# Layer 1 experts over rows sent to 128 blocks by owner, with routing by groups of four tiles

### Which function is being tuned?

```python
logits = x @ classifier_weight.T                          # 2048 x 40
scores = softmax(logits)
_, topk_idx = top_k(scores + e_score_correction_bias, 6)
topk_w = take_along_axis(scores, topk_idx, axis=1) * 2.5
w_full = zeros((T, 40)).at[arange(T)[:, None], topk_idx].add(topk_w)
out = x * w_full[:, 32:].sum(axis=-1, keepdims=True)
for e in range(32):
    gate, up = split(x @ Wgu[e].T, 2, axis=-1)            # 128 columns each
    out += w_full[:, e:e + 1] * (silu(gate) * up @ Wd[e].T)
```

### Which lines change?

`route` and `silu_experts` of layer 1 are replaced by `dispatch` and `silu_blocks`. `dispatch` normalises, chooses, counts and places group by group. Each expert gets blocks of 128 rows as they fill up, 128 blocks in all. GpSimd scatters the normalised rows to their places in device memory while the next group is worked on. All 32 experts' weights are loaded and split in this stage and stay in the array. `silu_blocks` takes the 128 blocks in 64 pairs: it loads a pair's rows, turns and splits them, multiplies by the weights of the two owners, turns the hidden values, multiplies again and stores the rows. GpSimd fetches each row's six results back, and VectorE adds them. The buffer of rows is zeroed from the first context attention on, in eight pieces.

```diff
-def silu_experts(nc, K, xs, M, w_dram, NR, I):      # whole function, shown above
+NB1 = (NT * TOP1 * P - NR1) // P + NR1 + 1           # 128 blocks of 128 rows
+def dispatch(nc, K, xs, R, M, w_dram):
+        @block.sync
+            for e in range(NR):
+                if e >= 3:
+                    sp.wait_ge(M["s"]["w_lo"], e - 2)
+                sp.dma_start(stage[:, e % 3, :], w_dram[e]).then_inc(w_in[e % 3], 16)
+        @block.gpsimd
...
+            for g in range(NG):
+                if g + 1 < NG:
+                    norm_pool(pool, S, Bs[(g + 1) % 2], K, g + 1)
+                pool.wait_ge(S["placed"], g + 1)
+                for t in range(TG):
+                    for c in range(TOP):
+                        pool.indirect_dma_start(
+                            out=M["sent"], out_offset=bass.IndirectOffsetOnAxis(ap=M["place"][:, g * TG + t, c:c + 1], axis=0),
+                            in_=Bs[g % 2]["xn"][:, t, :], in_offset=None, bounds_check=ROWS - 1,
+                            oob_is_err=False).then_inc(scattered[g], 16)
...
+        @block.vector
...
+            def picks(g):
+                if g >= 2:
+                    dve.wait_ge(scattered[g - 2], 16 * TG * TOP)
+                norm_apply(dve, S, Bs[g % 2], xs, g)
+                if g + 1 < NG:
+                    norm_stats(dve, S, Bs[(g + 1) % 2], xs, g + 1)
+                dve.wait_ge(S["logits"], g + 1)
...
+            def places(g):      # about 30 small chained operations, ends in:
...
+                dve.tensor_copy(M["place"][:, g * TG:(g + 1) * TG, :], far8[:]).then_inc(S["placed"], 1)
+            def settle(g):      # block owners, the weights pw, the zero experts into xs
...
+            for g in range(NG):
+                picks(g)
+                places(g)
+                settle(g)
+                for e in split_of(g):
+                    dve.wait_ge(M["s"]["w_hi"], e + 1)
+                    dve.tensor_tensor(M["wl"][:, e, :], stage[:, e % 3, :], M["wh"][:, e, :], ALU.subtract).then_inc(M["s"]["w_lo"], 1)
...
+def silu_blocks(nc, K, xs, M):
+    NP = NB1 // 2
+    NX, NY = 4, 4
+    done = [((TOP1 * GT * (g + 1) - NR1) // P + NR1 + 1) // 2 for g in range(NG)]   # 28, 40, 52, 64 pairs
...
+        @block.gpsimd
+            pool.memset(got[:], 0.0).then_inc(S["cleared"], 1)
+            pool.wait_ge(S["cleared"], 1)
+            for T in range(NT):
+                g, t = T // TG, T % TG
+                if t == 0:
+                    for b in range(NY):
+                        pool.wait_ge(stored[b], 16 * ((done[g] - b + NY - 1) // NY))
+                if g >= 1:
+                    pool.wait_ge(S["summed"], (T - TG + 1) * TOP1)
+                for c in range(TOP1):
+                    pool.indirect_dma_start(out=got[:, t, c, :], out_offset=None, in_=M["back"][0:2 * done[g] * P, :], ...
+        @block.vector
...
+            for m in range(NP):
+                if m + 1 < NP:
+                    product(m + 1)
+                low_h(m)
+                if m + 3 < NP:
+                    low_x(m + 3)
+                ready = sum(m >= d + 6 for d in done) * TG * TOP1
+                for _ in range(3):
+                    if todo and len(todo) > NT * TOP1 - ready:
+                        combined(*todo.pop(0))
+            for T, c in todo:
+                combined(T, c)
+        @block.scalar
...
+            for m in range(NP):
+                if m + 1 < NP:
+                    silu(m + 1)
+                high_h(m)
+                if m + 3 < NP:
+                    high_x(m + 3)
+                out_rows(m)
+        @block.tensor
...
+            def body(i, last):
+                for m in range(BP):                       # BP = 4 pairs
+                    if m + 3 < BP or not last:
+                        turn(i, m + 3)                    # 4 transposes
+                    if m + 2 < BP or not last:
+                        es[m + 2] = owners(i, m + 2)
+                        first(i, m + 2, es[m + 2])        # 12 products, 256 columns
+                    second(i, m, es[m])                   # 6 products, 256 columns
+                    if m + 1 < BP or not last:
+                        turn_h(i, m + 1)                  # 2 transposes
...
 decoder:
-            softmax_attention(nc, K, xs, WX, "xa", ctx_dram=A["ctx_T"])
+            softmax_attention(nc, K, xs, WX, "xa", ctx_dram=A["ctx_T"], clear=(sent1, M0["zero"]))
...
-            M = mixture_buffers(m, nc, "m1", NE1)
-            route(nc, K, xs, R1, "r1", NE1, TOP1, NR1, M)
-            silu_experts(nc, K, xs, M, A["L1_ffn_w"], NR1, I1)
+            M1 = dispatch_buffers(m, nc, sent1)
+            dispatch(nc, K, xs, R1, M1, A["L1_ffn_w"])
+            silu_blocks(nc, K, xs, M1)
```

More of the change, by code:

```diff
@@ L349, in pair_bias, with softmax_attention @@
     pool.tensor_tensor(tile_of(xs, i, h * HT + t), tile_of(xs, i, h * HT + t), bias[:], ALU.add).then_inc(S["biased"], 1)
-def softmax_attention(nc, K, xs, W, pre, ctx_dram=None, causal=False, G=None, loads=()):
+def softmax_attention(nc, K, xs, W, pre, ctx_dram=None, causal=False, G=None, loads=(), clear=None):
     NH, HD = 16, 16
@@ L417, in _, with zeros @@
             def _(sp):
+                rows = clear[0].shape[0] // (2 * NG)
+                def zeros(at):
+                    sp.dma_start(clear[0][at, :].rearrange("(b p) c -> p b c", p=P),
+                                 clear[1][:].unsqueeze(1).to_broadcast([P, rows // P, C])).then_inc(K["s"]["cleared"], 16)
                 sp.dma_start(cT[:], ctx_dram[:, :, 0:HK].rearrange("k p t -> p k t")).then_inc(S["ctx_in"], 16)
+                zeros(bass.ds(0, rows))
                 with sp.Fori(1, 2 * NG) as g:
@@ L421, in _ @@
                     sp.dma_start(cT[:], ctx_dram[:, :, bass.ds(g * HK, HK)].rearrange("k p t -> p k t")).then_inc(S["ctx_in"], 16)
+                    zeros(bass.ds(g * rows, rows))
         @block.gpsimd
@@ L1597, in _ @@
                 sp.wait_ge(stored[m], 16 * (LAST + 1 + (m < REST)))
+            sp.wait_ge(K["s"]["cleared"], 16 * 2 * NG)
         @block.gpsimd
@@ L1756, in _, with dispatch_buffers, sb @@
             bodies(pe, body)
-def silu_experts(nc, K, xs, M, w_dram, NR, I):
[L1761 to L1764, removed]
+def dispatch_buffers(ctx, nc, sent):
+    def sb(n, s, d=F32):
+        return ctx.enter_context(nc.sbuf_tensor(f"m1_{n}", s, d))
+    s = named_semaphores(ctx, nc, "m1", "w_hi w_lo w_in0 w_in1 w_in2 scattered0 scattered1 scattered2 scattered3")
+    return dict(s=s, place=sb("place", [P, NT, 8], mybir.dt.int32), pw=sb("pw", [P, NT, TOP1]), owner=sb("owner", [1, NB1], mybir.dt.int32),
+                wh=sb("wh", [P, NR1, 3 * C], BF16), wl=sb("wl", [P, NR1, 3 * C], BF16),
+                sent=sent, back=nc.dram_tensor("back1", (NB1 * P, C), F32, kind="Internal").ap())
@@ L1765, in silu_experts @@
+def silu_blocks(nc, K, xs, M):
+    NP = NB1 // 2
+    BP = 4
+    I = I1
+    NX, NY = 4, 4
+    done = [((TOP1 * GT * (g + 1) - NR1) // P + NR1 + 1) // 2 for g in range(NG)]
     with ExitStack() as ctx:
@@ L1770, in pb @@
             return ctx.enter_context(nc.psum_tensor("se_" + n, s, d))
[L1772 to L1785, removed]
-        block = ctx.enter_context(nc.Block())
-        def wgu(buf, p, kc, half):
-            return buf[:, p, kc * 2 * I + half * I:kc * 2 * I + (half + 1) * I]
+        xr = sb("xr", [P, NX, 2, C])
+        xh = sb("xh", [P, 2, KC, 2, P], BF16)
@@ new lines, in silu_blocks @@
+        xl = sb("xl", [P, 2, KC, 2, P], BF16)
+        sg = sb("sg", [P, 2, 2, I])
+        hf = sb("hf", [P, 2, 2, I])
+        hh = sb("hh", [P, 2, 2, P], BF16)
+        hl = sb("hl", [P, 2, 2, P], BF16)
+        yr = sb("yr", [P, NY, 2, C])
+        got = sb("got", [P, TG, TOP1, C])
+        px = [pb(f"px{b}", [P, KC, 2, P]) for b in range(2)]
+        pg = [pb(f"pg{b}", [P, 2, 2 * I]) for b in range(2)]
+        ph = [pb(f"ph{b}", [P, 2, 256]) for b in range(2)]
+        py = [pb(f"py{b}", [P, 2, C]) for b in range(2)]
@@ new lines, in silu_blocks, with bodies @@
+        names = [f"{n}{b}" for n, k in (("rows", NX), ("stored", NY), ("got", TG)) for b in range(k)]
+        S = named_semaphores(ctx, nc, "se", " ".join(names) + " cleared turned xhi xlo gu silu prod h_turned hi lo used y_out summed")
+        rows, stored, arrived = ([S[f"{n}{b}"] for b in range(k)] for n, k in (("rows", NX), ("stored", NY), ("got", TG)))
+        block = ctx.enter_context(nc.Block())
+        def bodies(eng, body):
+            with eng.Fori(0, NP // BP - 1) as i:
+                body(i, False)
+            body(NP // BP - 1, True)
@@ L1791, in _, with two, hidden @@
+        def two(rows_of_pair):
+            return rows_of_pair.rearrange("(a p) c -> p a c", p=P)
+        def hidden(m):
+            return ph[m % 2][:, :, 0:P]
         @block.sync
         def _(sp):
[L1793 to L1807, removed]
+            def load(m):
```

(132 more changed lines are left out.)

187 lines of the change are left out of this document (added).

### What does the profiler show before the change?

One profiled execution on the slowest core, in us unless ns is written; L12 is line 12 of the kernel. 1 busy time (PEld: TensorE's weight loads), 2 busy tenths in 40 slices (PEclk: granted clock), 3 DMA queues, 4 the chain that ended last, 5 costly groups with the idle time before them and its releaser, 6 DMA issues. The chain is left out here.

```text
span 1703.0 us, 31425 instructions
## 1 busy us (share of the span) xinstructions
PE 1387.4 (81%) x10120; PEld 971.8 (57%) x10191; DVE 1036.8 (61%) x2359; ACT 710.3 (42%) x2379; POOL 498.1 (29%) x641
## 2 busy tenths in 40 slices
PE   4885888653999998388873888754999999999996
PEld 2554666532888887266552566542655655555654
DVE  1544666551755554378854665445777877787776
ACT  1223766411454544266651777622333333333332
POOL 2774554236880000466633443310000000000000
PEclk9898999755999999699997899765999999999999
DMA  8220000013441111200005454111000000000001
GB/s 269 75 87 30 14 12 13 1 37 118 124 131 42 49 49 37 92 25 22 17 1 99 87 112 97 31 25 46 29 28 18 28 28 18 28 28 24 22 1 50
DMA packets 69193, 87.04 MB, mean 51 GB/s; under 512 B 7928, under 2 KB 50944, under 8 KB 69120
## 3 DMA queue, kind: packets, MB, share of 16 engines
q1 hardware_dynamic: 63488, 69.34, 15.1%
q0 software_dynamic: 5632, 16.78, 3.2%
HBM read 59.36 MB, written 26.74 MB: 51 GB/s over the span
## 5 line engine op out<-in xcount | busy, mean ns | idle before, releaser
L1866 DVE SCALAR_TENSOR_TENSOR xs<-se_py,se_ew,xs 128x256 f32<-128x256 f32 x512 | 211.6, 476 | 12.1 <-PE se_py L1908 12.1
L1819 ACT ACTIVATE se_sg<-se_pg 128x512 f32<-128x512 f32 x128 | 76.5, 597 | 337.6 <-PE se_pu L1897 337.6
L1853 DVE TENSOR_TENSOR se_hf<-se_sg,se_pu 128x512 f32<-128x512 f32 x128 | 87.8, 686 | 100.9 <-ACT se_sg L1819 100.1
L1908 PE MATMUL se_py<-se_wh,se_hh 128*128 128x256 bf16 x512 | 139.5, 273 | 4.6 <-DVE se_hl L1857 4.6
L1908 PE MATMUL se_py<-se_wh,se_hl 128*128 128x256 bf16 x512 | 139.5, 273 | 0.0
L1908 PE MATMUL se_py<-se_wl,se_hh 128*128 128x256 bf16 x512 | 139.5, 273 | 0.0
L1051 ACT ACTIVATE ha_p<-ha_sc,ha_nm 128x128 f32<-128x128 f32 x256 | 92.0, 410 | 68.8 <-PE ha_tp L1149 48.8
L1634 DVE TENSOR_TENSOR gb_hb<-gb_ph,sp_b 128x512 f32<-128x512 f32 x92 | 63.6, 691 | 91.2 <-PE gb_ph L1718 89.3
L600 ACT ACTIVATE sa_p<-sa_sc,sa_nm 128x128 f32<-128x128 f32 x256 | 91.5, 394 | 63.1 <-DVE sa_nm L481 35.3
L1897 PE MATMUL se_pg<-m_xl,se_wh 128*128 128x512 bf16 x247 | 94.1, 381 | 23.9 <-DVE se_wl L1848 23.5
L600 ACT ACTIVATE xa_p<-xa_sc,xa_nm 128x128 f32<-128x128 f32 x256 | 91.5, 395 | 47.4 <-PE xa_tp L684 33.4
(11 more groups left out here) (316 smaller groups left out, 3508.4 us busy)
## 6 DMA issues: line engine op xcount, KB each, us to landing
se_stage<-in_L_ffn_w SPq DMA_DIRECT2D x32, 384.0 KB, 3.0
sp_stage<-in_L_ffn_w SPq DMA_DIRECT2D x32, 256.0 KB, 2.6
sp_stage<-in_L_ffn_w POOLq DMA_DIRECT2D x32, 256.0 KB, 2.9
sent_rows<-sp_zero SPq DMA_DIRECT2D x1, 5888.0 KB, 19.2
gb_xr<-sent_rows SPq DMA_DIRECT2D x23, 256.0 KB, 2.9
back_rows<-gb_yr SPq DMA_DIRECT2D x23, 256.0 KB, 2.2
xs<-in_x SPq DMA_DIRECT2D x4, 512.0 KB, 5.6
xa_cT<-in_ctx_T SPq DMA_DIRECT2D x8, 256.0 KB, 2.7
```

What stands on the lines that cost most here:

```text
L1819: act.activation(sg[:, u % 2, :], pg[u % 2][:], ACT.Silu).then_inc(S["silu"], 1)
L1853: dve.tensor_tensor(hf[:, u % NHB, :], sg[:, u % 2, :], pu[u % 2][:], ALU.mult).then_inc(S["prod"], 1)
L1866: op = dve.scalar_tensor_tensor(out=xs[:, T, :], in0=py[u % 2][t // 2][:, t % 2, :], scalar=ew[:, p % EB, T:T + 1], in1=xs[:, T, :], op0=A ...
L1908: op = pe.matmul(py[u % 2][t // 2][:, t % 2, :], h[:, u % NHB, t * P:(t + 1) * P], w[:, p % EB, WG:], start=(m == 0), stop=(m == 2))
```

### What were the times without the change?

| what | value |
|---|---|
| median of three runs | 1702.29 us |
| the profiled execution's own time | 1704.69 us |
| span of the profile | 1703.0 us |
| mean granted TensorE clock over the span | 0.91 |
| busy: TensorE / VectorE / ScalarE / GpSimd | 1387.4 / 1036.8 / 710.3 / 498.1 us |
| layer 1: first normalisation of `route` | at 1131.7 us |
| layer 1: first expert's low weights (`se_wl`) | at 1183.2 us |
| layer 1: last sum into `xs`, then the four stores of `out` | to 1693.5 us, issued from 1694.3 us |
| stretch 1300 to 1500 us: TensorE / VectorE / ScalarE busy, granted clock | 197.44 / 157.85 / 66.49 us, 1.00 |

### What did the forecast say?

TensorE was taken to bound the expert stage and VectorE dispatch's groups; 1300 to the end of dispatch + 8 filling + 186 pairs + 37 tail + 10 stores = 1541 us, predicted as 1540, between 1490 and 1595 us, faster with 0.96.

### Did it help?

New time over old: 0.9897, so faster.

The changed kernel takes 1683.94 us (median of four runs, 1682.32 to 1686.63) against 1702.67 us of the kernel before, run beside it. The ratio is 0.9897, with a 95% interval of 0.987 to 0.9923: faster by about 1%, where 1540 us, or 9.5%, was forecast.

A forecast was written before the change was run, and what follows sets the result against it.

The forecast's parts named there:

- 2.7 to 3.2 us per pair, 186 us for 64: Expert stage: 42 pairs at 2.75 us, bound by TensorE, and 22 with sums at 3.2 us give 186 us.
- built alike: Layer 0's gelu_blocks as price source: 23 blocks of 96 products and 4 transposes, 0.1125 us per short instruction.
- filling and 64 pairs: Expert stage from its start to the last pair: 186 us for pairs and about 8 for filling, 194 us.
- the way to no gain at all: Expert stage: clock-halving gaps and a ScalarE-VectorE chain, pairs about 5.3 us, about 1702 us; within 0.5% 0.02, slower 0.02.
- VectorE in pairs with sums: Expert stage, about 22 pairs: three sums of 0.48 us on top of VectorE's 1.5 us; 3.2 us per pair expected.
- Filling: Start of the expert stage: filling the pipeline takes about 8 us.
- Dispatch: Layer 1 stage before the experts: ends about 4 + 3x37 + 20 + 33 = 168 us after 1131.7, near 1300 us.
- three groups: In dispatch: each group of four tiles takes 37 us on VectorE alone, counted as 3x37 in dispatch's time.
- the scatters: In dispatch: 1.29 us each, 31 us per group, hidden except the last, which follows the last places.
- the tail behind the last pair: After the last pair: group 3's 24 gathers, 31 us, unhidden, and their sums and landing, 6 us; 37 us in all.
- the stores: End of the kernel: stores take 10 us, as before.
- Zeroing under the attention: Zeroing the buffer of rows lies under attention and should cost nothing.

### Why was the prediction wrong?

**The main cause.** The sum priced a pair of blocks by TensorE's array and left out its sequencer. The sequencer takes TensorE's instructions in order and hands the products to the array. The new expert loop makes it read 12 block owners into registers per four pairs, among 96 short instructions. A read takes about 0.65 us of the sequencer (written out without a loop, going from two to four reads per pair lengthened a pair from 3.31 to 4.61 us), and beyond what the sequencer can do ahead of the array, the array stands still. With constant owners and nothing else changed, the kernel took 1568.0 us instead of 1683.9: the reads, with the slow clock that they bring, cost 116 us.

**The step that failed: 2.7 to 3.2 us per pair, 186 us for 64.** It was taken from layer 0's blocks, "built alike", at 0.1125 us per instruction. The price of an instruction was right: with constant owners and no loop a pair took 2.64 us, and filling and 64 pairs 194.4 us, against 194 forecast. But layer 0's loop makes five reads for four blocks, one for 77 products, and a block takes 11 us; here there is a read for every eight instructions. So layer 0's rows could not show the cost of a read: from 426 to 674 us TensorE was busy 246.7 of 248 us, and its waits without a named cause in the kernel before were

```profile
PE gb_px L1703 <- issue: 1.0, 4, 0.5
```

The term for the reads was put at nothing, and the changed kernel needed 315.6 us. The Trainium skill, page "Advanced Engine Details and Errata", section "Sequencer Loop", says that the sequencer reads one instruction after another, pushes the engine's into a queue and starts control instructions itself, and that other engine instructions can be read and queued meanwhile. The traces agree with the order of work, since a pair grows with the number of reads; they don't show the last point for a read, since the transposes behind the four reads at the loop's head, which use none of these owners, began only after 2.9 us.

**The clock.** With four reads at the loop's head the array stood still for 2.9 us, and a second gap of 1.2 us followed. At the edge looked at, the granted clock fell from 1.00 to 0.50 for about seven microseconds; over the stage it was 0.86. Taking away those four reads alone, in the same loop, gave 1609.6 us and a clock of 1.00: 74 us, of which by estimate the reads themselves explain about 42 (16 rounds of 2.6 us) and the slow clock about the rest. The prediction named as the way to no gain at all gaps that halve the clock and a chain that TensorE waits out, at 5.3 us per pair. The gaps came, at 4.7 us per pair, but from the sequencer and not from ScalarE or VectorE, whose chain was done in time: with constant owners TensorE was busy 60.00 of 60.00 us (1340 to 1400 us).

**VectorE in pairs with sums.** Forecast at 3.2 us per pair, since three sums add 1.5 us to VectorE. With constant owners and no loop most such pairs took about 2.7 us; but TensorE waited six times for VectorE, 11.7 us in all, and in the two longest of these waits (4.4 and 2.1 us) VectorE itself stood waiting for gathered rows. Filling took longer than its 8 us: the first pair's result came 14.9 us after the first row load. That the stage came out within 1 us of the forecast's 194 is therefore partly luck. In the changed kernel the pairs were too slow for the sums to matter.

**Dispatch.** Forecast to end near 1300 us; the experts' stage began at 1316.7 us. Part of that is three groups at 39.8 instead of 37 us, from waits for the weights' staging buffers: with six buffers instead of three the stage began 13 us earlier, and the kernel took 1672.7 us. Another part is that ten microseconds pass between the last scatter (1306.6 us) and the next stage, where 2 were allowed; what fills them no run shows. At the same place in layer 0 of the kernel before 5 us pass (407.2 to 412.3 us).

**What was right.** That the kernel gets faster, the scatters at 1.28 us each, the tail behind the last pair (39.3 us against 37) and, nearly, the stores (13.3 us against 10). Zeroing under the attention cost little: the layer 1 stage starts at 1133.5 us, against 1131.7 before; how much of the 1.8 us is zeroing and how much the new stage's own setup isn't shown.

### What carries over to other kernels?

Price a loop of short matrix products on two clocks: the array's time and the sequencer's, with every register read counted at its own duration, and take the price from a loop with as many reads per product. A read that costs nothing in one loop is a wall in a loop with a tenth of the products between reads. When a trace shows TensorE idle "by issue", vary the number of control instructions before their place: here moving the reads gained 6 us, and removing them 36 (both without the loop).

### What did the runs show of the hardware?

A read of a register by TensorE cost about 0.65 us at the margin: written out without a loop, pairs took 2.64, 2.86, 3.31 and 4.61 us with none, one, two and four reads. How the 0.65 us divide within a read no run shows. With four reads per pair, idle gaps of up to 1.9 us in every pair left the granted clock at 1.00 from 1340 to 1590 us, while in the changed kernel the 2.9 us gap at the edge of the loop, with a gap of 1.2 us behind it, was followed by about seven microseconds at 0.50.
